# Two work banks and three score slots instead of one common ring, and small-head attention layers done in two halves of their heads

**Trace summary.** One profiled execution on the slowest core, in us unless ns is written; L12 is line 12 of the kernel. 1 busy time (PEld: TensorE's weight loads), 2 busy tenths in 40 slices (PEclk: granted clock), 3 DMA queues, 4 the chain that ended last, 5 costly groups with the idle time before them and its releaser, 6 DMA issues.

```text
span 1634.2 us, 38316 instructions
## 1 busy us (share of the span) xinstructions
PE 1472.3 (90%) x14360; PEld 1190.1 (73%) x14360; DVE 1133.0 (69%) x3474; ACT 941.3 (58%) x2221; POOL 390.2 (24%) x761
## 2 busy tenths in 40 slices
PE   3979999999999999999999999999999999978545
PEld 2767777878787787878787787878778787866333
DVE  2345567778867677878867676877867777867563
ACT  3757565655565765656566665666566665643202
POOL 2322221323222221322223221322223222310000
PEclk9989999999999999999999999999999999988765
DMA  5252453443445353443444353434444343323120
GB/s 174 92 161 87 131 174 103 124 124 107 125 138 151 106 159 109 132 118 109 138 137 151 106 159 97 126 113 121 149 138 151 106 141 109 119 82 117 48 85 8
DMA packets 156533, 197.02 MB, mean 121 GB/s; under 512 B 12336, under 2 KB 149312, under 8 KB 150080
## 3 DMA queue, kind: packets, MB, share of 16 engines
q1 hardware_dynamic: 156352, 194.57, 39.6%
HBM read 138.69 MB, written 55.57 MB: 119 GB/s over the span
## 4 chain that ended last, share of the span: by engine, by line
PE 62%; DVE 18%; DMA 7%; ACT 6%; issue 4%; POOL 1%; SPq 1%; DVEq 0%; POOLq 0%; ACTq 0%
PE SC L1074 26%; PE SC L1317 5%; PE SC L1294 5%; PE SC L1132 5%; DVE neg_max L979 5%; PE SC L1145 5%; PE SC L1160 4%; ACT ring L714 3%; PE SC L1255 3%; DMA KS<-scratch 3%; PE SC L1266 2%; PE SC L1258 2%; ACT PT L735 1%; PE SC L1300 1%; DVE tmp L1005 1%
## 5 line engine op out<-in xcount | busy, mean ns | idle before, releaser
L642 POOL TENSOR_SCALAR ring<-ring,rec 128x256 f32<-128x256 f32 x512 | 251.9, 510 | 683.2 <-DVE rec L865 683.2
L979 DVE TENSOR_REDUCE neg_max<-SC 128x3 f32<-128x384 f32 (+1 forms) x512 | 283.3, 618 | 32.9 <-PE SC L1266 18.5
L714 ACT ACTIVATE ring<-ring,low 128x256 f32<-128x256 f32 x512 | 253.3, 498 | 59.5 <-DVE low L857 59.5
L735 ACT ACTIVATE PT<-SC 128x768 f32<-128x768 f32 (+1 forms) x256 | 223.5, 917 | 71.0 <-PE SC L1294 53.9
L857 DVE CUSTOM_DVE_ANT_0 ring<-SC,ring 128x256 f32<-128x256 f32 x512 | 183.8, 419 | 44.6 <-DMA ring<-in_fside 27.7
L722 ACT ACTIVATE PT<-SC 128x1024 f32<-128x1024 f32 x128 | 129.6, 1025 | 97.4 <-PE SC L1145 96.9
L650 POOL TENSOR_SCALAR veps<-mv 128x2 f32<-128x2 f32 x64 | 30.7, 480 | 480.8 <-DVE mv L829 480.8
L1294 PE MATMUL SC<-QS,KS 50*128 50x256 f32 (+3 forms) x1024 | 128.4, 332 | 16.9 <-DMA QS<-max_scratch 12.8
L1132 PE MATMUL SC<-KT,QT 64*128 64x256 f32 x1024 | 139.3, 395 | 0.0
L1145 PE MATMUL SC<-ident,ring 128*128 128x128 f32 x1024 | 133.2, 275 | 2.4 <-POOL ring L642 2.0
L1160 PE MATMUL SC<-PT,V 128*64 128x256 f32 x1024 | 129.2, 390 | 3.8 <-ACT PT L722 3.6
(11 more groups left out here) (195 smaller groups left out, 3849.6 us busy)
## 6 DMA issues: line engine op xcount, KB each, us to landing
ring<-in_fside SPq DMA_DIRECT2D x128, 512.0 KB, 4.1
scratch<-qk_parts SPq DMA_DIRECT2D x192, 256.0 KB, 2.6
QS<-scratch SPq DMA_DIRECT2D x32, 768.0 KB, 5.1
KS<-scratch SPq DMA_DIRECT2D x32, 768.0 KB, 6.6
c_nat<-in_ctx SPq DMA_DIRECT2D x32, 256.0 KB, 4.6
x_nat<-in_x SPq DMA_DIRECT2D x16, 256.0 KB, 3.4
out<-xb SPq DMA_DIRECT2D x16, 256.0 KB, 2.1
ring<-in_w0q SPq DMA_DIRECT2D x1, 1024.0 KB, 5.2
```

The lines of the kernel that those rows point to most:

```text
L642: ins = g.tensor_scalar(s, s, rec0[:, p % NR, a, qh:qh + 1], 1.0, ALU.mult, ALU.mult)
L714: ins = s.activation(s_, s_, ACT.Exp, bias=low[:, p % NR, a, qh:qh + 1], scale=-1.0, accum_out=sums[:, p % NR, a, qh:qh + 1])
L735: s.activation(PTa[:, n % NPT, :, cols], slot_of(pair)[:, :, cols], ACT.Exp, scale=scale)\
L979: v.tensor_reduce(out=neg_max[:, 0:blocks, NP * gr + p], in_=w[:, gr, 0:blocks * width] .rearrange("p (h t) -> p h t", h=blocks), axis=AX. ...
```

**Starting point.**

| | before |
|---|---|
| time, median of 3 runs | 1638.04 us (1632.12 to 1638.35) |
| profiled execution: time, span | 1636.0 us, 1634.2 us |
| PE busy | 1472.3 us, 90% of the span, 14,360 matmuls |
| DVE, ACT, POOL busy | 1133.0, 941.3, 390.2 us |
| mean granted clock of TensorE | 0.962 |
| chain that ended last | PE 62%, DVE 18%, DMA 7%, ACT 6%, issue 4% |

**Computes.**

```python
# wide layer (x): 16 heads of 64; bias and graph_attn_bias are the same input
scores = einsum('bhqd,bhkd->bhqk', qh / sqrt(dk), kh) + bias + graph_attn_bias
out = layernorm(merge(softmax(scores) @ vh) @ wo + bo + q)

def _mha(x, kv, Wq, Wk, Wv, mask, causal):          # small-head layers a and b: 16 heads of 16
    Q, K, V = (x @ Wq) * m, (kv @ Wk) * m, (kv @ Wv) * m
    energy = einsum('bhsk,bhtk->bhst', Q, K)
    lengths = sum(energy[:, :, 0, :] != 0, axis=-1)
    energy = where(cols >= lengths, -inf, energy)
    if causal: energy = where(cols[None, :] > cols[:, None], -inf, energy)
    return merge(softmax(energy / sqrt(dk)) @ V) * m

x1 = layernorm(x + _mha(x, x, ..., causal=True))           # a
x2 = layernorm(x1 + _mha(x1, context, ..., causal=False))  # b
z = maximum(x2 @ fc1.T + b1, 0) * mask0                    # f
out = layernorm(x2 + (z @ fc2.T + b2) * mask0)
```

**Change tried.** PSUM is divided: two banks W0 and W1 are taken in turn by all work products, and three slots of two banks are taken in turn by scores and turned pairs. Each small-head layer is divided into two halves of four head pairs: the loads of the stacks (qs0, qs1, ks0, ks1), the turned maxima (mT0, mT1) and their way through DRAM (mx0, mx1) are steps of a half. The list of steps is a new one, with lags from -1 to 2 in nearly all steps, and 3 for f.h, f.o, f.n and f.st. The products and their shapes are the same, save for two more transposes of maxima in each small-head layer and their copies.

```diff
 SCHEDULE = """
-x.sc0 x.ex0 x.n:1 x.v1 b.v:3 a.T:1 b.mx:3 b.Bt0:3 b.Bt1:3 x.rc0 x.sc1 b.Bt2:3 a.q:1 b.Bt3:3 b.Bw0:3 b.Bt4:3
-b.Bt5:3 a.k:1 b.Bw1:3 b.Bt6:3 a.n:2 b.Bt7:3 x.qk2 a.qs:1 a.first:1 b.Bw2:3 x.ex1 b.Bw3:3 x.qk3 x.tn0 x.rc1
-x.v2 a.len:1 b.z:3 x.tn1 x.v3 x.sc2 x.ex2 x.sc3 x.wg0 x.rc2 x.wg1 a.ks:1 b.n:3 x.ex3 a.v:1 x.qk4 x.rc3 f.T:3
-x.qk5 a.A0:1 a.A1:1 x.tn2 a.A2:1 a.A3:1 x.tn3 a.A4:1 a.A5:1 a.A6:1 x.sc4 x.wg2 x.wg3 a.A7:1 x.sc5 x.ex4 x.rc4
-b.ld:2 f.h:3 x.qk6 x.ex5 a.mT:1 x.rc5 x.pr0 b.T:2 a.mx:1 x.tn4 f.o:3 x.qk7 x.tn5 b.cT:2 b.q:2 x.sc6 a.Bt0:1
-x.ex6 x.sc7 x.rc6 x.wg4 x.ld:-1 x.wg5 f.n:3 a.Bt1:1 f.st:3 a.Bt2:1 b.k:2 a.Bt3:1 a.Bw0:1 a.Bt4:1 a.Bt5:1
-a.Bw1:1 a.Bt6:1 a.Bt7:1 b.qs:2 x.ex7 b.first:2 a.Bw2:1 x.rc7 b.ks:2 x.in:-1 a.Bw3:1 b.len:2 a.z:1 x.tn6 x.tn7
-x.wg6 b.A0:2 b.A1:2 x.wg7 b.A2:2 x.qk0:-1 b.A3:2 b.A4:2 x.pr1 b.A5:2 b.A6:2 x.v0:-1 b.A7:2 x.qk1:-1 x.ln
-b.mT:2
+x.ex4 a.mT0:1 x.sc5 x.wg3 x.ex5 x.rc4 f.h:3 a.mx0:1 a.A4:1 a.A5:1 x.qk6 x.qk7 b.T:2 x.rc5 a.Bt0:1 a.Bt1:1
+a.A6:1 f.o:3 x.tn4 b.q:2 x.tn5 a.Bw0:1 a.A7:1 b.cT:2 x.sc6 a.Bt2:1 a.Bt3:1 b.qs0:2 a.mT1:1 a.mx1:1 x.ld:-1
+b.k:2 x.pr0 b.first:2 x.ex6 b.ks0:2 a.Bw1:1 x.rc6 x.wg4 x.wg5 a.Bt4:1 f.n:3 a.Bt5:1 x.sc7 x.in:-1 a.Bt6:1
+a.Bt7:1 b.qs1:2 b.ks1:2 b.len:2 b.ld:1 b.A0:2 x.ex7 b.A1:2 b.A2:2 a.Bw2:1 x.rc7 x.tn6 x.qk0:-1 b.A3:2 b.A4:2
+x.qk1:-1 b.mT0:2 x.tn7 b.A5:2 b.A6:2 a.Bw3:1 x.wg6 b.A7:2 x.sc0:-1 x.wg7 b.v:2 b.mx0:2 x.ex0:-1 b.Bt0:2
+x.sc1:-1 x.rc0:-1 b.mT1:2 x.v0:-1 b.Bt1:2 a.z:1 b.Bt2:2 b.Bt3:2 b.Bw0:2 x.pr1 x.ex1:-1 x.qk2:-1 b.mx1:2
+x.qk3:-1 x.ln x.rc1:-1 b.Bt4:2 x.v1:-1 b.Bt5:2 b.Bw1:2 f.st:3 x.n b.Bt6:2 b.Bt7:2 b.Bw2:2 a.T a.n:1 x.tn0:-1
+x.tn1:-1 x.sc2:-1 b.Bw3:2 a.q a.k x.sc3:-1 a.qs0 x.v2:-1 a.first x.ex2:-1 x.v3:-1 x.rc2:-1 x.ex3:-1 b.z:2
+a.ks0 a.qs1 x.qk4:-1 x.rc3:-1 x.qk5:-1 x.tn2:-1 a.len a.ks1 b.n:2 a.v f.T:2 a.A0 a.A1 a.A2 x.wg0:-1 x.wg1:-1
+a.A3 x.tn3:-1 x.wg2:-1 x.sc4:-1
 """.split()
 
 
@@ -66,15 +67,15 @@
 
 
 WORK = {"x.in": ("xT", "cT"), "x.v": "0123", "x.qk": "01234567", "x.wg": "01234567", "x.pr": "01",
-        "T": "", "cT": ("c0", "c1"), "q": "", "k": "", "first": "", "v": "", "len": "", "mT": "", "Bw": "0123",
+        "T": "", "cT": ("c0", "c1"), "q": "", "k": "", "first": "", "v": "", "len": "", "mT": "01", "Bw": "0123",
         "z": ("z0", "z1"), "f.T": "", "f.h": "", "f.o": ("o0", "o1")}
 SCORES = {"x.sc": "01234567", "A": "01234567"}
 PAIRS = {"x.tn": "01234567", "Bt": "01234567"}
 SLOTS = {**SCORES, **PAIRS}
-NSLOT = 4
+NSLOT = 3
 NORMS = {"x.ln": "", "z": "", "f.o": ""}
 CASTS = {"x.in": ("xT", "cT"), "T": "", "cT": ("c0", "c1"), "f.T": ""}
-LAYERS = ("q", "k", "first", "v", "mT", "z", "cT", "ld")
+LAYERS = ("q", "k", "first", "v", "z", "cT", "ld")
...
         self.work, self.scores, self.pairs, self.norms, self.casts = map(
             self.places, (WORK, SCORES, PAIRS, NORMS, CASTS))
-        self.bank, self.nth, self.before = {}, {}, {}
-        last, filled, slot, half_open = [None] * (2 * NSLOT), [0] * (2 * NSLOT), -1, None
-        for use in self.places({**WORK, **SLOTS}):
-            if use in self.work and half_open is not None:
-                k, half_open = half_open, None
-            else:
-                slot = (slot + 1) % NSLOT
-                k = 2 * slot
-                if use in self.work:
-                    half_open = k + 1
-            banks = [k] if use in self.work else [k, k + 1]
-            self.bank[use] = k
-            self.before[use] = [h for h in dict.fromkeys(last[b] for b in banks) if h is not None]
-            self.nth[use] = filled[k]
-            for b in banks:
-                last[b] = use
-            if use in self.work:
-                filled[k] += 1
+        self.slots = self.places(SLOTS)
+        self.held = list(self.slots)
...
-        self.ends = [k for k in self.pairs if k[0][2:] == "Bt7"]
+        self.ends = [[k for k in self.pairs if k[0][2:] == f"Bt{4 * g + 3}"] for g in range(2)]
...
         SCa = [t[:, :, :, :].rearrange("p a h q -> p a (h q)") for t in SC]
+        W = [stack.enter_context(nc.psum_tensor(f"W{n}", [P, 512], F32)) for n in range(2)]
...
-        work_full = [sem(f"work_full{n}") for n in range(2 * NSLOT)]
-        work_free = [sem(f"work_free{n}") for n in range(2 * NSLOT)]
+        work_full = [sem(f"work_full{n}") for n in range(2)]
+        work_free = [sem(f"work_free{n}") for n in range(2)]
...
         def wait_read(eng, *uses):
 
-            last = {}
-            for use in uses:
-                last[plan.bank[use]] = max(plan.nth[use] + 1, last.get(plan.bank[use], 0))
-            for n, count in last.items():
-                eng.wait_ge(work_free[n], count)
-
-        def wait_released(eng, use):
-
-            holders = plan.before[use]
-            wait_read(eng, *(last for last in holders if last in work))
-            for last in holders:
+
+            for n in range(2):
+                places = [work[use] for use in uses if work[use] % 2 == n]
+                if places:
+                    eng.wait_ge(work_free[n], max(places) // 2 + 1)
+
+        def wait_work_free(eng, use):
+
+            wait_at_least(eng, work_free[work[use] % 2], work[use] // 2)
+            return W[work[use] % 2]
+
+        def wait_work_full(eng, use):
+
+            eng.wait_ge(work_full[work[use] % 2], work[use] // 2 + 1)
+            return W[work[use] % 2]
+
+        def filled(ins, use):
+            return ins.then_inc(work_full[work[use] % 2], 1)
+
+        def freed(ins, use):
+            return ins.then_inc(work_free[work[use] % 2], 1)
+
+        def wait_slot_free(eng, use):
+
+            k = plan.slots[use] - NSLOT
+            if k >= 0:
+                last = plan.held[k]
                 if last in pairs:
                     eng.wait_ge(exp_done, pairs[last] + 1)
-                elif last in scores:
+                else:
                     for a in range(2):
                         eng.wait_ge(a_free[a], scores[last] + 1)
-
-        def work_of(use):
-            return SCa[plan.bank[use] // 2][:, plan.bank[use] % 2]
-
-        def wait_work_free(eng, use):
-
-            wait_released(eng, use)
-            return work_of(use)
-
-        def wait_work_full(eng, use):
-
-            eng.wait_ge(work_full[plan.bank[use]], plan.nth[use] + 1)
-            return work_of(use)
-
-        def filled(ins, use):
-            return ins.then_inc(work_full[plan.bank[use]], 1)
-
-        def freed(ins, use):
-            return ins.then_inc(work_free[plan.bank[use]], 1)
-
-        def wait_slot_free(eng, use):
-
-            wait_released(eng, use)
             return slot_of(use)
 
         def slot_of(use):
-            return SCa[plan.bank[use] // 2]
+            return SCa[plan.slots[use] % NSLOT]
...
-            def stack_queries(m, j):
-
-                n = layer("q", m, j)
+            def stack_queries(m, j, g):
+
+                n, half = layer("q", m, j), slice(4 * g, 4 * g + 4)
                 if n > 0:
-                    sp.wait_ge(sc_full, pairs[plan.ends[n - 1]] + 1)
+                    sp.wait_ge(sc_full, pairs[plan.ends[g][n - 1]] + 1)
                 sp.wait_ge(q_stored, 48 * n + 48)
-                sp.dma_start(QS1[loaded].bitcast(F32), stacked[n % 2, 0]).then_inc(stacks_in, 16)
-
-                sp.dma_start(QS1[max_at[0]:max_at[0] + 1].bitcast(F32), KS1[0:1].bitcast(F32)).then_inc(stacks_in, 16)
-
-            def stack_keys(m, j):
-                n = layer("first", m, j)
+                sp.dma_start(QS1[loaded, half].bitcast(F32), stacked[n % 2, 0, :, half]).then_inc(stacks_in[g], 16)
+
+                sp.dma_start(QS1[max_at[0]:max_at[0] + 1, half].bitcast(F32), KS1[0:1, half].bitcast(F32))\
+                    .then_inc(stacks_in[g], 16)
+
+            def stack_keys(m, j, g):
+                n, half = layer("first", m, j), slice(4 * g, 4 * g + 4)
                 sp.wait_ge(k_stored, 48 * n + 48)
-                sp.dma_start(KS1[loaded].bitcast(F32), stacked[n % 2, 1]).then_inc(stacks_in, 16)
+                sp.dma_start(KS1[loaded, half].bitcast(F32), stacked[n % 2, 1, :, half]).then_inc(stacks_in[g], 16)
 
                 sp.wait_ge(drop_stored, 16 * n + 16)
                 for gr in range(2):
-                    sp.dma_start(KS1[drop_at[gr]:drop_at[gr] + 1].bitcast(F32), drop_scratch[n % 2, gr].unsqueeze(0))\
-                        .then_inc(drop_in, 16)
-
-            def store_maxima(m, j):
-                wait_read(sp, (f"{m}.mT", j))
-                sp.dma_start(max_scratch[layer("mT", m, j) % 2], max_row.bitcast(F32)).then_inc(max_stored, 16)
-
-            def maxima(m, j):
-                n = layer("mT", m, j)
-                sp.wait_ge(max_stored, 16 * n + 16)
+                    sp.dma_start(KS1[drop_at[gr]:drop_at[gr] + 1, half].bitcast(F32),
+                                 drop_scratch[n % 2, gr, half].unsqueeze(0)).then_inc(drop_in[g], 16)
+
+            def store_maxima(m, j, g):
+                wait_read(sp, (f"{m}.mT{g}", j))
```

(82 more changed lines are left out.)

**Effect.** New time over old: 1.0031, so close to no change.

The time went from 1638.2 us to 1644.1 us (medians of 20 runs each). The ratio is 1.0031, with a 95% interval of 1.0016 to 1.0046: a small loss, where a gain of 15 us was forecast. The profiled execution has a span of 1646.9 us, against 1634.2 us before; it is one of the slower of the 20 (1648.6 us, where they lie between 1635.3 and 1650.3 us), so its 12.7 us are more than the 5.9 us between the medians.

A forecast was written before the change was run, and what follows sets the result against it. The prediction took TensorE to bound the kernel, busy 193.96 us of 200 in a steady stretch. Its terms, -22 + 9 - 10 + 8 = -15 us, gave 1623 us, with a range of 1590 to 1660 us.

The forecast's parts named there:

- three waits of 26 us: Between 120 and 1400 us, TensorE's waits for stacked keys, DRAM maxima and weighed values; most should go, about -22 us.
- The transposes: Two more transposes in each small-head layer add 64 of them, at 141 ns per weight load: +9 us.
- The drain: In the last batch, the second half's scores cover the first half's round trip in two layers: about -10 us.
- The work banks: A bank must be filled and emptied within about 3.2 us, so part of the products wait: about +8 us.
- The way to the slow side that the prediction named: ScalarE and VectorE release both banks late nearly everywhere: 48 us lost, about 1671 us; 0.25 for slower by over 0.5%.

**Why the prediction was wrong.**

The forecast was 1623 us, 15 us faster; measured were 1644.1 us, 6 us slower, inside the range of 1590 to 1660 us but on the other side of no change.

**The main cause.** In the small-head layer b the keys go through DRAM before the first score product. The new list puts the load of the second half's maxima, which waits until their store has landed, and the load of the next batch directly ahead of the key stores in the one transfer queue. The keys come late, TensorE waits for them for 33.1 us between 120 and 1400 us (9.0 us before), and its granted clock in that stretch falls from 1.00 to 0.98. With only those two steps moved behind the key stores, and no compute engine's order changed, the kernel took 1613.5 us; with the maxima's load alone moved, 1617.4 us; with the batch load alone moved, 1633.5 us, since it then came late itself, behind the same wait. So the load of the maxima at the head of the queue is the larger part.

**The step that failed.** The prediction counted three waits of 26 us (for the stacked keys, for the maxima from DRAM, and for the weighed values) and let 22 us of them go, since 70 to 95 products stand between the turned maxima and their use, and between the weighed values and their transpose. That was right for these two, which were 17 us and are gone from the steady part. The keys were in the same sum, but the distance from the key product to the first score product was never read from the list, nor was the order of the transfer queue between them: TensorE went dry some 12 us behind the key product (314.3 to 326.1 us in one batch), and the keys landed 16 us behind it. Before the change TensorE had 13.3 us of other work there (321.8 to 335.1 us), and the keys landed after 13.9 us. The three waits together grew from 26 us to 33.1 us.

**The term that was missing.** No term stood for the clock. The longest wait, of 4.1 us, was followed by 10.3 us at a granted clock of 0.69, and from 120 to 1400 us about 50 us ran at half clock. Over that stretch TensorE was busy for 101.2 ns per product, and for 100.3 ns with both steps moved and the clock at 1.00, so the slower clock cost about 12 us, by an estimate from these numbers. Its idle time was 47.2 us, against 27.6 us with both steps moved.

**The transposes** of the maxima, forecast at +9 us: TensorE's busy time on them went from 12.8 us (64 of them) to 25.2 us (128), +12.4 us; how much of it overlaps with other products is not shown.

```profile
L1282 PE MATMUL SC<-ident,neg_max 128*16 128x128 f32 x64 | 12.8, 284 | 11.6 <-DVE neg_max L979 11.6
L1271 PE MATMUL W<-ident,neg_max 128*8 128x128 f32 x128 | 25.2, 280 | 4.3 <-DVE neg_max L966 2.8 <-DVE neg_max L973 1.4
```

The size was about right, but in part by luck: the 141 ns were read from the weight load of another transpose, of 128 columns, and the weight loads of these take 84 ns.

**The drain**, forecast at -10 us: the time from the start of the last score product of layer b to the end fell from 45.8 us to 38.8 us, -7.0 us. The fill was not forecast: the first such product starts 9.9 us earlier.

**The work banks**, forecast at +8 us: the waits for them are 10.2 us from 120 to 1400 us. But the ring before had waits for a slot, 5.9 us in its longest line, so the banks added nearer 4 us. The way to the slow side that the prediction named, banks that come free late nearly everywhere, did not happen in the changed kernel: with the common ring put back and all else kept it took 1649.5 us, no less than with the banks. It did happen with the old list: two work banks put into the kernel before, with its list and its whole layers, took 1785.6 us.

**What would have been right.** With both steps moved, the 15 batches between the first and the last score product of layer b took 1571.4 - 231.1 = 1340.3 us, 4.5 us less than before the change; the prediction's steady terms, -22 + 9 + 8, make -5 us.

```profile
L1247 PE MATMUL SC<-KS,QS x512: 271/279/580, 231.1 to 1571.4; 64*128 64x256 f32 x87, 49*128 49x256 f32 x84
```

That the sum agrees is partly luck: of the 26 us of waits 13.1 us stayed and not 4 us, and the waits for the banks were partly there before; TensorE's idle time from 120 to 1400 us fell from 43.2 to 27.6 us, -15.6 us, where -22 + 8 = -14 us were counted. The rest of that kernel's gain lies in the fill and the drain. What the halves and the new list give each by itself is not shown, since no run has one without the other.

**What to carry to other kernels.**

When one queue issues all transfers in program order, a step that waits for a store to land delays every store behind it: read the list once as the queue sees it, and put what a long chain waits for ahead of such a step. For each product that is fed through DRAM, compare the work that stands between its producer and itself with the whole way (queue, store, load), and not only the steps that the change is about. A wait of some microseconds on a busy TensorE should be priced with the half-clock stretch that can follow it.

**What the runs showed of the hardware.**

- Two loads of 256 KB issued directly ahead of three stores slowed the stores' landing. From the end of the stores' issue to the load that waits for them it took 4.1 us on average over 13 batches of the changed kernel (3.1 to 5.3 us) and 4.3 us with only the maxima's load moved (3.4 to 5.0 us); with the bulk loads behind the stores and the maxima's load ahead it took 2.8 us (2.3 to 4.0 us).
- The clock did not fall for every wait, and the length of the wait alone does not tell. In the changed kernel, 11 waits for the keys' extra rows of 2.7 us on average went with a granted clock of 0.98 over the stretch. Behind a wait of 1.1 us at 520 us it was 0.86 over the next 12 us. With both steps moved it was 0.86 behind the longest wait, of 1.7 us at 698 us, and 1.00 behind the other 12, one of them 1.5 us long.
- A wait of SyncE stands at the head of its queue, and all transfers behind it wait too: in one batch of the changed kernel 1.9 us between 315.73 and 317.63 us, with nothing issued. The Trainium skill, "DMA: Bandwidth & Descriptors", section "Anatomy of one DMA — SWDGE (gpsimd) path", which is about transfers that GpSimd issues, says that a wait for a semaphore is made on the issuing sequencer before dispatch, and not by the DMA engines; the timeline of SyncE agrees with the first part, and no run here shows the second.
